# A fused attention and FFN kernel: the weight transposes of attention put later, one FP4 block put into the tail of the MX stage, and another order of loads and stores

## The diff under test

In attention the transpose of a tick's second weight tile (`turn_w`) moves behind the second half of the output product, and its high and low parts (`w_high`, `w_low`) move from the end of the same tick to the front part of the next one. SyncE issues the transposed context first, then the store, the context, and the next x last. In the last ticks of the MX stage (from tick NU, where `drain` is NU = 128) TensorE does the gate groups and the up product of FP4 block 0 of group 0, with the work of ScalarE and VectorE that belongs to them, and VectorE decodes block 8 there. The words and scales for it are issued at tick NU, and the wait for all stores of the MX stage stands behind the scales of block 9 now. `unless_drained` leaves out of the pipeline what was done ahead.

```diff
--- before.py
+++ after.py
@@ -268,16 +268,16 @@
                 load_w(next_w)
                 next_w += 1
+            if 1 <= t - 1 < B:
+                load_ct(t - 1)
             if 0 <= t - 3 < B:
                 store_x(t - 3)
             if t == B - 1:
                 yield
+            if 2 <= t + 2 < B:
+                load_c(t + 2)
             if 3 <= t + 2 < B:
                 load_x(t + 2)
-            if 1 <= t - 1 < B:
-                load_ct(t - 1)
-            if 2 <= t + 2 < B:
-                load_c(t + 2)
             if t == B:
                 sp.wait_ge(klo_ready, B * ST)
@@ -429,6 +429,8 @@
             if t == 0:
                 q_hi(t)
+            if at_tick(t - 2, 1) is not None:
+                w_high(at_tick(t - 2, 1))
             for k in (0, 1):
                 if at_tick(t, k) is not None:
@@ -448,8 +450,6 @@
                 e_hi(n, 2)
                 e_hi(n, 3)
-            if at_tick(t - 1, 1) is not None:
-                w_high(at_tick(t - 1, 1))
             if scored:
                 v_hi(n)
@@ -557,6 +557,8 @@
                 if at_tick(t, k) is not None:
                     w_values(at_tick(t, k), k, t)
+            if at_tick(t - 2, 1) is not None:
+                w_low(at_tick(t - 2, 1))
             for k in (0, 1):
                 if at_tick(t, k) is not None:
@@ -584,8 +586,6 @@
                 e_lo(n, 2)
                 e_lo(n, 3)
-            if at_tick(t - 1, 1) is not None:
-                w_low(at_tick(t - 1, 1))
             if t == B:
@@ -693,8 +693,6 @@
             if 0 <= o < B:
                 out(o, range(0, DB // 2))
-            if at_tick(t - 1, 1) is not None:
-                turn_w(at_tick(t - 1, 1))
             if t == B + 1:
                 pe.wait_ge(projections_loaded, 16 * 4)
@@ -704,6 +702,8 @@
             if 0 <= o < B:
                 out(o, range(DB // 2, DB))
+            if at_tick(t - 1, 1) is not None:
+                turn_w(at_tick(t - 1, 1))
             if t == B:
                 pe.wait_ge(rows_ready, 1)
@@ -976,7 +976,6 @@
                     load_w(i + NL)
                 fp4_early(u)
-            all_stored(sp)
             fp4_rest()
@@ -1055,15 +1054,20 @@
             for u in range(first, last):
                 before(attention, u)
+                if u > NU + 1:
+                    fp4_early(u)
                 if 0 <= u - 3 < NU:
                     turn_h(u - 3)
+                if u == NU + 1:
+                    fp4_early(u)
                 if 0 <= u - 4 < NU:
                     down(u - 4)
                 if w_at(u, 2) is not None:
                     turn_w(w_at(u, 2))
-                fp4_early(u)
+                if u <= NU:
+                    fp4_early(u)
                 if 0 <= u < NU:
                     gate_up(u)
@@ -1133,6 +1137,8 @@
                 if 0 <= u - 1 < NU:
                     silu(u - 1)
+                if u > NU:
+                    fp4_early(u)
                 if 0 <= u - 3 < NU:
                     h_high(u - 3)
@@ -1231,6 +1238,10 @@
                 if 0 <= u - 1 < NU:
                     hidden(u - 1)
+                if NU < u <= NU + 2:
+                    add_y(visit_ending[u - 5])
+                if u > NU:
+                    fp4_early(u)
                 if 0 <= u - 3 < NU:
                     h_low(u - 3)
@@ -1245,13 +1256,14 @@
                 if w_at(u, 2) is not None:
                     w_low(w_at(u, 2))
-                if u - 5 in visit_ending:
+                if u - 5 in visit_ending and not NU < u <= NU + 2:
                     add_y(visit_ending[u - 5])
                 if w_at(u, 0) is not None:
                 if u % 2 == 0 and 0 <= (u + 4) // 2 < NT:
                     norm_stats((u + 4) // 2)
-                fp4_early(u)
+                if u <= NU:
+                    fp4_early(u)
             fp4_rest()
@@ -1424,6 +1436,13 @@
         return stage
+    def unless_drained(body, b):
+
+        def stage(n, slot):
+            if b or not (isinstance(n, int) and n == 0):
+                body(n, slot, b)
+        return stage
+
     def sync(sp):
         def load(n, slot):
@@ -1475,14 +1494,21 @@
                         load_words(i // BCH + 1)
+            if u == drain:
+                for i in range(AHEAD * BCH, (AHEAD + 1) * BCH):
+                    load_scales(i)
+                load_words(AHEAD + 1)
+
         def rest():
-            load(1, 1)
-            load_summary(1)
-            for b in range(AHEAD, FB):
+            for b in range(AHEAD + 1, FB):
                 for i in range(b * BCH, (b + 1) * BCH):
                     load_scales(i)
-                    if i == b * BCH and b + 1 < FB:
-                        load_words(b + 1)
+                if b + 1 < FB:
+                    load_words(b + 1)
+                if b == AHEAD + 1:
+                    all_stored(sp)
+                    load(1, 1)
+                    load_summary(1)
             with sp.Fori(0, NG - 2 * U + 1, U) as base:
                 for j in range(U):
@@ -1644,18 +1670,29 @@
             if TURN <= u < TURN + GT:
                 x_part(0, 0, (u - TURN,))
+            if u == drain + 1:
+                gate_group(0, 0, 0, 1)
+            if u == drain + 2:
+                gate_group(0, 0, 0, 2)
+                gate_group(0, 0, 0, 3)
+            if u == drain + 3:
+                for i in range(AHEAD * BCH, (AHEAD + 1) * BCH):
+                    weights(i)
+                product(0, 0, 0)
         def rest():
             stages = []
             for b in range(FB):
-                stages.append(last_block(product, b))
-                stages.append((1, lambda n, slot, b=b: gate_group(n, slot, b, 1)))
-                stages.append((1, lambda n, slot, b=b: gate_group(n, slot, b, 2)))
+                lag, of_last = last_block(product, b)
+                stages.append((lag, of_last if b != 1 else unless_drained(product, 0)))
+                stages.append((1, unless_drained(lambda n, slot, b: gate_group(n, slot, b, 1), b)))
+                stages.append((1, unless_drained(lambda n, slot, b: gate_group(n, slot, b, 2), b)))
                 stages.append(last_block(h_part, b))
-                stages.append((1, lambda n, slot, b=b: gate_group(n, slot, b, 3)))
+                stages.append((1, unless_drained(lambda n, slot, b: gate_group(n, slot, b, 3), b)))
                 if b == 1:
                     stages.append((2, add_y))
-                stages.append((1, first_group(weights, b + AHEAD)))
+                if b:
+                    stages.append((1, first_group(weights, b + AHEAD)))
                 if b in between:
                     stages.append((0, between[b]))
@@ -1787,16 +1824,23 @@
             if TURN <= u < TURN + GT:
                 x_part(0, 0, (u - TURN,))
+            if u == drain + 1:
+                first_scaled(0, 0, 0)
+            if u == drain + 2:
+                silu(0, 0, 0)
         def rest():
             stages = []
             for b in range(FB):
-                stages.append((1, lambda n, slot, b=b: first_scaled(n, slot, b)))
+                stages.append((1, unless_drained(first_scaled, b)))
+                if b == 1:
+                    stages.append((1, first_group(w_hi, AHEAD)))
                 stages.append(last_block(h_part, b))
-                stages.append((1, lambda n, slot, b=b: silu(n, slot, b)))
+                stages.append((1, unless_drained(silu, b)))
                 if b == 0:
                     stages.append((2, squares_of))
-                stages.append((1, first_group(w_hi, b + AHEAD)))
+                if b:
+                    stages.append((1, first_group(w_hi, b + AHEAD)))
             run_pipeline(act.Fori, NG, U, 2, stages + [(0, x_part)], begin=1)
@@ -1875,17 +1919,23 @@
             if TURN <= u < TURN + GT:
                 turn_first(u - TURN)
+            if u == drain + 1:
+                gate(0, 0, 0, (0, 1))
+            if u == drain + 2:
+                gate(0, 0, 0, (2, 3))
+            if u == drain + 3:
+                up(0, 0, 0)
         def rest():
             halves = ((0, 1), (2, 3))
             for b in range(FB):
-                stages.append((1, lambda n, slot, b=b: gate(n, slot, b, (0, 1, 2))))
+                stages.append((1, unless_drained(lambda n, slot, b: gate(n, slot, b, (0, 1, 2)), b)))
                 if b == 0:
                     stages.append((2, lambda n, slot: down(n, slot, FB - 2, halves[0])))
                 elif b >= 2:
                     stages.append((1, lambda n, slot, b=b: down(n, slot, b - 2, halves[0])))
-                stages.append((1, lambda n, slot, b=b: gate(n, slot, b, (3,))))
+                stages.append((1, unless_drained(lambda n, slot, b: gate(n, slot, b, (3,)), b)))
                 if b == 0:
                     stages.append((2, lambda n, slot: down(n, slot, FB - 2, halves[1])))
...
```

(6 more changed lines are left out.)

## The program it belongs to

```python
x = x + tanh(g_xattn[0]) * L0_xattn(layernorm(x), ctx, ctx)      # 16 batches x 256 x 512
#   scores = q^T k over the sequence, softmax over rows, out = scores times v
x = x + tanh(g_ffn[0]) * L0_ffn(layernorm(x), gate_w, up_w, down_w)
#   x, h and the three weights rounded to FP8 in blocks of 32, 512 -> 2048 -> 512, silu(gate) * up
x = x + tanh(g_xattn[1]) * L1_xattn(layernorm(x), ctx, ...)      # a decayed scan of ctx, only its mean: one row per batch
x = x + tanh(g_ffn[1]) * L1_ffn(x, packed, scales)               # FP4 weights, 512 -> 1408 -> 512, then RMS norm
```

## Where the time went without the edit

| | before |
|---|---|
| median of 3 runs | 2155.02 us (2154.29 to 2158.73) |
| the profiled execution | 2155.07 us, span 2153.3 us |
| TensorE busy | 2059.8 us (96%) |
| VectorE busy | 1563.2 us (73%) |
| ScalarE, GpSimd busy | 710.5 us, 751.9 us |
| mean DMA rate | 78 GB/s |

### Its profile

One profiled execution on the slowest core, in us unless ns is written; L12 is line 12 of the kernel. 1 busy time (PEld: TensorE's weight loads), 2 busy tenths in 40 slices (PEclk: granted clock), 3 DMA queues, 4 the chain that ended last, 5 costly groups with the idle time before them and its releaser, 6 DMA issues.

```text
span 2153.3 us, 27276 instructions
## 1 busy us (share of the span) xinstructions
PE 2059.8 (96%) x9270; PEld 1661.7 (77%) x9270; DVE 1563.2 (73%) x2891; ACT 710.5 (33%) x1247; POOL 751.9 (35%) x807
## 2 busy tenths in 40 slices
PE   6888889999999999999999999997999999999997
PEld 4666668888888888888888888876888888878886
DVE  7888768878888887665666855666786776867854
ACT  6777623333333332221231121222323223223232
POOL 7778535544544554332342422332010110110100
PEclk9999999999999999999999999999999999999999
DMA  4544322222222222233333112332011011010000
GB/s 152 186 162 152 122 74 80 78 83 84 79 78 80 83 79 79 93 123 122 117 98 98 64 54 69 114 115 88 1 50 40 11 50 40 11 50 15 26 20 20
DMA packets 96846, 168.91 MB, mean 78 GB/s; under 512 B 9267, under 2 KB 21683, under 8 KB 96708
## 3 DMA queue, kind: packets, MB, share of 16 engines
q1 hardware_dynamic: 96708, 167.14, 23.2%
HBM read 112.54 MB, written 54.56 MB: 78 GB/s over the span
## 4 chain that ended last, share of the span: by engine, by line
PE 85%; DVE 2%; ACT 1%; issue 0%; DMA 0%; SPq 0%; POOL 0%; POOLq 0%; DVEq 0%; ACTq 0%
PE pUp L113 30%; PE pY L113 22%; PE pGate L113 16%; PE pGate L1820 5%; PE pHT L113 3%; PE pHT L989 3%; PE pXT L1820 2%; PE pXT L989 1%; PE pOut L113 1%; PE pXT L1872 0%; DMA fp_scales_bc<-in_fp_scales 0%; PE pScores L113 0%; DVE x3T_lo L1603 0%; DMA x_quantised<-x_after_attention 0%; ACT x3T_hi L1754 0%
## 5 line engine op out<-in xcount | busy, mean ns | idle before, releaser
L884 POOL TENSOR_TENSOR h_quantised<-h_quantised,h_rounders 128x512 f32<-128x512 f32 x128 | 151.8, 1186 | 535.5 <-DVE h_quantised L878 535.5
L1196 DVE TENSOR_TENSOR pUp<-h_quantised,pUp 128x512 f32<-128x512 f32 x128 | 88.6, 692 | 236.7 <-ACT h_quantised L1081 236.5
L113 PE MATMUL pY<-mx_w_hi,hT_hi 128*128 128x512 f32 x512 | 213.2, 416 | 3.2 <-DVE x_quantised L1226 3.2
L113 PE MATMUL pGate<-mx_w_hi,xT_hi 128*128 128x512 f32 x512 | 208.4, 407 | 4.1 <-DVE x_quantised L878 2.9
L113 PE MATMUL pGate<-mx_w_hi,xT_lo 128*128 128x512 f32 x512 | 203.3, 397 | 0.0
L113 PE MATMUL pGate<-mx_w_lo,xT_hi 128*128 128x512 f32 x512 | 203.2, 397 | 0.0
L113 PE MATMUL pUp<-mx_w_hi,xT_lo 128*128 128x512 f32 x512 | 202.3, 395 | 0.0
L113 PE MATMUL pY<-mx_w_hi,hT_lo 128*128 128x512 f32 x512 | 202.3, 395 | 0.0
L113 PE MATMUL pUp<-mx_w_hi,xT_hi 128*128 128x512 f32 x512 | 202.2, 395 | 0.0
L113 PE MATMUL pUp<-mx_w_lo,xT_hi 128*128 128x512 f32 x512 | 202.2, 395 | 0.0
L113 PE MATMUL pY<-mx_w_lo,hT_hi 128*128 128x512 f32 x512 | 202.0, 395 | 0.0
(11 more groups left out here) (216 smaller groups left out, 5057.1 us busy)
## 6 DMA issues: line engine op xcount, KB each, us to landing
w_tiles<-in_w_tiles SPq DMA_DIRECT2D x48, 256.0 KB, 3.1
xT_hi<-x_quantisedT_hi SPq DMA_DIRECT2D x48, 256.0 KB, 2.9
xT_lo<-x_quantisedT_lo SPq DMA_DIRECT2D x48, 256.0 KB, 3.7
x_quantised<-x_after_half_ffn SPq DMA_DIRECT2D x48, 256.0 KB, 2.6
x_tiles<-in_x SPq DMA_DIRECT2D x16, 512.0 KB, 3.8
ctx_tiles<-in_ctx SPq DMA_DIRECT2D x16, 512.0 KB, 5.8
ctx_transposed<-in_ctxT SPq DMA_DIRECT2D x16, 512.0 KB, 4.9
x_after_attention<-x_tiles SPq DMA_DIRECT2D x16, 512.0 KB, 3.0
```

The source lines that it names most:

```text
L113: mm = pe.matmul(out, stationary[a], moving[b], start=first and n == 0, stop=last and n == 2)
L884: pool.tensor_tensor(V_, V_, A_, ALU.subtract).then_inc(sub, 1)
L1196: dve.tensor_tensor(values, V[:, u % 2], values, ALU.mult).then_inc(h_ready, 1)
```

## Measured

The kernel now needs 1.7% less time.

| | before | after |
|---|---|---|
| median (lowest to highest), us | 2156.81 (2154.29 to 2158.73) | 2121.40 (2116.93 to 2123.47) |
| ratio, 95% interval | | 0.9834 (0.9813 to 0.9854) |
| profiled execution, us | 2155.07 | 2116.93 |
| its span, us | 2153.3 | 2115.1 |
| TensorE busy | 2059.8 us (96%) | 2045.3 us (97%) |

The account below looks back on a forecast made before the run. TensorE was taken to set the pace in both changed stages, attention and the MX drain. From 2155.0 us, 10 for attention and 15 for the drain were subtracted, giving 2130 us, 8 times in 10 between 2120 and 2142.

Parts of the forecast that it names:

- the attention term: Attention: 10 us won of TensorE's 29.7 us wait before second-tile transposes, from 0 to 18 us.
- the wait for the low part: Attention: TensorE's 29.7 us, eight times, before second-tile transposes, for VectorE's low part of the first tile; should nearly go.
- most of the freed time turn into other waits: Attention: scores of the next tick still need GpSimd and VectorE, so only 10 of 29.7 us are won.
- SyncE's order: Attention: transposed context brought before the wait for a landed store, worth about 1 us inside the 10 us.
- the last ticks of the MX stage (the drain): MX drain: 40.6 us pass for 21.8 us of work, 18.8 us are lost, some 15 us are won.
- The split that the prediction gave: MX drain losses: 9.3 us before a gate group, about 2 us at half clock, three waits of about 2 us.
- nothing downstream gives it back: After the MX drain: the FP4 stage keeps TensorE full, so the some 15 us won stay won.
- The way to slower: Attention: later transposes hold SyncE's weight loads, delaying context and x over 2 us per tick; 2172 us, slower 0.04.

## Afterwards

### Why the change made the kernel faster, and where the prediction was right or wrong

The forecast was 2130 us (2120 to 2142), the sum of 10 us from attention and 15 us from the end of the MX stage. Measured were 2121.4 us against 2156.8, ratio 0.9834 (0.9813 to 0.9854). The gain was 35.4 us against a forecast of 25, and the time lies near the lower edge of the range, since the attention term was half of what was measured.

**The main cause** of the 35.4 us is the removal of two kinds of stall of TensorE, and of the half clock that follows most of them. In attention it stood eight times, up to 5.3 us, 29.7 us in all, before the transpose of a tick's second weight tile, because the PSUM bank was still held by the first one, and the clock fell to half behind seven of the eight. With the transposes put back alone the kernel took 2139.5 us and attention was 21.9 us longer. At the end of the MX stage it stood 9.3 us behind a 5.57 us transfer of weight scales and four more times, 6.3 us in all, around the down products. With that part of the change left out alone the kernel took 2135.4 us, and the stretch from the last x transpose of the MX stage to the first FP4 transpose was 13.7 us longer. The profiles of before and after give 20.4 us for attention and 13.7 for this last part of the MX stage, together about 34 us.

**That the wait for the low part would nearly go, and most of the freed time turn into other waits: wrong in its parts.** The wait fell from 29.7 only to 12.3 us, and the wait before output products rose from 4.1 to 11.2. So 17.4 us were freed and 7.1 of them, less than half, turned into another wait. The 10.3 us that are left match the 10 of the forecast by luck: less was freed than forecast, and less of it was lost.

**That 10 us of attention are won: wrong in size; it was 20.4.** The step that failed is the attention term, forecast at 0 to 18 us: it was the wait's own share alone. It left out the clock, though the same prediction counted it in the drain. In the kernel before, TensorE runs at half clock after these waits: from 156 to 158 us the granted clock is 0.50 and matmuls start 0.43 us apart instead of 0.23, and from 60 to 240 us the mean clock is 0.93, against 1.00 after. The Trainium skill's page "TensorE: Matmul & The Clock Gate", in its Part 1, says that the throttled state is the default and that activity releases it, with 1.2 and 2.4 GHz as the two levels; the trace agrees on the levels, with 0.50 and 1.00 as the granted clock. That this is a cost by itself was shown without touching the order: with 14 matmuls of zeros put into seven of the waits, the kernel before stayed at clock 1.00 from 60 to 240 us, attention ended 8.3 us earlier, and the time was 2146.4 us, a ratio of 0.9964 (0.9951 to 0.9977). The same page of the Trainium skill, in its section "HAM oscillation — how this bites in real kernels", describes the pattern, a wait in every turn of a loop that makes the next stretch start throttled; the trace agrees, with half clock behind seven of the eight waits. How far shorter waits alone, without the clock, shorten attention was not measured.

**That SyncE's order is worth 1 us: wrong when the moves are there; without them it gave nothing.** With the old order of loads and stores and the moved transposes attention was 6.8 us longer, 8.4 up to the first x transpose (2127.2 us in all), with ScalarE waiting 13.1 us for the transposed context and the clock at 0.97 and 0.94 from 160 us on. With the new order and the transposes at their old place, attention was as long as before (274.2 us to the first `W_in` product, against 272.7). That TensorE's stall hid the value of the order in the kernel before fits its trace, where ScalarE waits only 5.6 us for that tensor, but it was not tried by itself. The new order also sends the next x last; the runs don't tell these parts of it from each other.

**What stops attention at 20.4 us: read from the traces, not tried.** VectorE is busy 49.24 of 54 us (91%) in the changed kernel, beside TensorE's 47.98, and was at 46.90 before. That limit was named in the prediction, and VectorE is the first engine to look at for more.

**That the last ticks of the MX stage (the drain) give 15 us: right, 13.7.** The split that the prediction gave, some 11 us for the wait behind the scales with its half clock and some 6 in the gaps between down products, was about right too, though its three waits of about 2 us between down products are four of 6.3 us in all. The larger part is the wait for scales and the half clock behind it: with the early fetch and decoding alone and no FP4 work among the down products, 10.0 of the 13.7 us stayed (2122.7 us in all). With the FP4 work alone and a late fetch, 3.5 us stayed (2130.7 us in all), and TensorE waited 8.3 us for VectorE, which waited for the scales, whose transfer SyncE issued only behind the landing of the last store.

**That nothing downstream gives it back: right.** From the last x transpose on, the stretch without the changed drain is 696.8 us in the kernel before and 696.7 with the attention changes alone; the end moves with what was won ahead of it. With the zeros in the waits that stretch took 698.7 us, so a single execution can differ there by 2 us.

**The way to slower: did not come.** It was that later transposes would hold SyncE's weight loads and everything behind them. SyncE does wait for them, but for 79.5 us in all from 30 to 260 us, where it was 102.3 before, and the transposed context arrives in time: ScalarE has no wait for it left.

### What to carry to other kernels

Price a TensorE stall as its length plus the slow stretch behind it: look at the granted clock in windows of 2 us after each repeated wait of some microseconds, not at a mean of 0.93 over 50 us. Where a wait can't be removed, a probe with harmless matmuls inside it measures the clock's share alone. Here the value of an order of loads was only seen with the larger stall gone, so such changes are to be tried together and undone one at a time. A landmark that closes a stage is to be checked against a second one some microseconds on, for a slow stretch just behind the first changed its answer by up to 3 us here (21.9 and 25.1). And at a seam between two stages, first look for the transfer that the next stage issues only when the old one has ended.

### What the runs showed of the hardware that was not expected

The half clock in attention comes back with the stall, behind seven of eight waits, and is gone from 60 to 240 us when a gap of about 4 us is filled with 3.2 us of zeros: adding 98 matmuls made a kernel 7.3 us faster (2146.35 against 2153.66 us).

Some executions have one stall of 2.0 to 2.3 us in the FP4 pipeline, with no releaser but issue. In the profile of before it is this row of TensorE's waits from 1500 us on, and the clock falls behind it, to 0.96 in the window around it:

```profile
PE pGate L1820 <- issue: 2.3, 1, 2.3
```

```profile
1860.00:1900.00 40.00, 37.02 (x162) 29.71 (x162) 21.70 (x38) 12.97 (x26) 2.47 (x4) 0.96 0.01 2
```

From the first FP4 transpose to the end are 608.9 us there (2153.3 - 1544.4), and 604.7 in the profile of after (2115.1 - 1510.4). With the attention changes alone the profile has it as well (2.0 us, 608.5 us to the end, and the clock falls behind it), and so has the one with the early fetch alone (2.2 us, 607.3 us, at a clock of 1.00). The profiles with the transposes put back, the old order, the zeros and the late fetch don't (604.7 to 604.8 us). All three profiles with the stall are of kernels that do no work of FP4 block 0 in the drain, but the one with the zeros does none there either and has no stall. One profile of each kernel doesn't tell chance from a tie to that part of the change, so the 4.2 us are not counted as a gain here, and what causes the stall stays open.
